# Up steps of the first tile split in pairs, and half of its second layer norm moved to ScalarE

## The diff under test

The gates of t0 stay one step each. Their high and low halves are made for two steps at a time, 128x512 elements in one instruction (`h0_hi_pair`, `h0_lo_pair`), after the gate of the step behind the pair; the buffers `full` become one tensor so that a pair is one access pattern. Weight casts 4 and 5 move from behind steps 2 and 3 to ahead of step 0 and behind the silu of step 1. LN2 of blocks 2 and 3 of t0 moves from VectorE (subtract, multiply) to ScalarE (Identity with scale rstd and bias -mean*rstd); VectorE makes that bias for both blocks in one small instruction (`shift_mid`). The second turn is made ahead of step 6 and not 5. The sums for the range check shrink accordingly.

```diff
--- before.py
+++ after.py
@@ -99,8 +99,8 @@
 
 
 
-        bad = sb("bad", [P, NWC + 4 * KH])
-        lo_sum = sb("lo_sum", [P, 4 * KH])
+        bad = sb("bad", [P, NWC + 3 * KH])
+        lo_sum = sb("lo_sum", [P, 3 * KH])
         bad_sum = sb("bad_sum", [P, 1])
         fine = sb("fine", [1, 1], I32)
 
@@ -114,11 +114,13 @@
         mean_var = sb("mean_var", [P, 4, J, 2])
         rstd = sb("rstd", [P, 4, J])
         y_shift = sb("y_shift", [P, 2, J])
+        mid_shift = sb("mid_shift", [P, J // 2])
         table_seed = sb("table_seed", [P, 1])
 
         x_op = sb("x_op", [P, KD, L])
         h_op = [sb(f"h{i}_op", [P, KH, L]) for i in range(3)]
-        full = [sb(f"full{i}", [P, L]) for i in range(UNIT_BUFS)]
+        full_all = sb("full", [P, UNIT_BUFS, L])
+        full = [full_all[:, i, :] for i in range(UNIT_BUFS)]
         b_rounded = full[1][0:B_PARTS, 0:D // 2].bitcast(BF16)
 
         ffn = [psum(f"ffn{i}") for i in range(4)]
@@ -164,6 +166,7 @@
         mid_ready = sem("mid_ready")
         y_shifted = sem("y_shifted")
         mid_settled = sem("mid_settled")
+        mid_shifted = sem("mid_shifted")
         ln2_out = sem("ln2_out")
         turn2_done = sem("turn2_done")
         x_hi = sem("x_hi")
@@ -230,6 +233,9 @@
         def half_cols(h):
             return slice(h * HL, (h + 1) * HL)
 
+        def pair_of(i, cols):
+            return full_all[:, i % UNIT_BUFS:i % UNIT_BUFS + 2, cols]
+
         def up_part(t, i):
 
             if t.par:
@@ -266,10 +272,10 @@
 
         STATS1, LN1 = 13, 14
         TURN1, DRIVE, SCAN, READOUT, Y, MID, LN2, TURN2, SETTLE = 4, 5, 5, 6, 6, 7, 8, 10, 11
-        SECOND_HALF = 5
-
-
-        UP_CASTS = {2: (4,), 3: (5,), 11: (6,), 12: (7,), 13: (8,), 14: (9,), 15: (10, 11)}
+        SECOND_HALF = 6
+
+
+        UP_CASTS = {11: (6,), 12: (7,), 13: (8,), 14: (9,), 15: (10, 11)}
         MIX_CASTS = {3: (12, 13), 4: (14, 15), 5: (16, 17), 6: (18, 19), 12: (20,), 13: (21,)}
         UP_CHECKS = {11: 0, 12: 1}
         MIX_CHECKS = ({3: 2, 4: 3, 11: 4, 12: 5, 13: 6, 14: 7}, {4: 8, 5: 9, 6: 10})
@@ -670,6 +676,12 @@
                     act.activation(state[:, :, 0:HL], ffn[3][:, :].rearrange("p (k n) -> p k n", k=KD),
                                    ACT.Copy).then_inc(drive_copied, 1)
 
+                def ln2_on_act(j):
+
+                    act.wait_ge(mid_shifted, exact + 1)
+                    act.activation(normed[:, j, :], x_mid[0][:, j, :], ACT.Identity, bias=mid_shift[:, j - J // 2:j - J // 2 + 1],
+                                   scale=rstd[:, 2, j:j + 1]).then_inc(ln2_out, 1)
+
                 def silu(t, i):
                     c, _, cols = up_part(t, i)
                     act.wait_ge(up_done, up_no(t, i))
@@ -681,6 +693,14 @@
                     act.activation(full[i % UNIT_BUFS][:, cols], up_banks(t, i)[0], ACT.Silu,
                                    scale=silu_scale[:, c:c + 1]).then_inc(silu_done, 1)
 
+                def h0_hi_pair(t, i):
+
+                    if exact:
+                        return
+                    c, seq, cols = up_part(t, i)
+                    act.wait_ge(h0_done, up_no(t, i + 1))
+                    act.activation(hi(h_op[0])[:, c:c + 2, seq], pair_of(i, cols), ACT.Copy).then_inc(h0_hi, 2)
+
                 def h0_hi_part(t, i):
                     if exact:
                         return
@@ -690,6 +710,14 @@
 
                 def up(t, i):
                     silu(t, i)
+                    if t.par == 0:
+                        if i == 1 and not exact:
+                            cast_w(CASTS_UP + 1)
+                        if i >= 2 and i % 2 == 0:
+                            h0_hi_pair(t, i - 2)
+                        if i == UP_STEPS[0] - 1:
+                            h0_hi_pair(t, i - 1)
+                        return
                     if i:
                         h0_hi_part(t, i - 1)
                     if i == UP_STEPS[t.par] - 1:
@@ -736,9 +764,13 @@
                 turn2_hi(t0, 0)
                 drive_copy()
                 if not exact:
+                    cast_w(CASTS_UP)
                     act.wait_ge(consts, 4)
                 for i in range(UP_STEPS[0]):
                     up(t0, i)
+                    if i == 2:
+                        for j in blocks_of(1):
+                            ln2_on_act(j)
                     if i == SECOND_HALF - 1:
                         turn2_hi(t0, 1)
                     for c in UP_CASTS.get(i, ()):
@@ -849,6 +881,13 @@
                     dve.scalar_tensor_tensor(out=y_shift[:, t.par, :], in0=mean_var[:, 1, :, 0], scalar=-1.0,
                                              in1=rstd[:, 1, :], op0=ALU.mult, op1=ALU.mult).then_inc(y_shifted, 1)
 
+                def shift_mid():
+
+                    dve.wait_ge(rstd_done[2], block_no(t0, J - 1))
+                    dve.scalar_tensor_tensor(out=mid_shift[:, :], in0=mean_var[:, 2, J // 2:J, 0], scalar=-1.0,
+                                             in1=rstd[:, 2, J // 2:J], op0=ALU.mult, op1=ALU.mult) \
+                        .then_inc(mid_shifted, 1)
+
                 def ln2(t, j):
                     normalise(2, t, j, normed, x_mid[t.par]).then_inc(ln2_out, 1)
 
@@ -879,8 +918,24 @@
                         dve.wait_ge(h0_hi, up_no(t, i))
                     split(h_op[0], (slice(None), c, seq), full[i % UNIT_BUFS][:, cols], 0, h0_split, lo_sum[:, i:i + 1])
 
+                def h0_lo_pair(t, i):
+                    c, seq, cols = up_part(t, i)
+                    dve.wait_ge(h0_done if exact else h0_hi, up_no(t, i + 1))
+                    part, src, total = (slice(None), slice(c, c + 2), seq), pair_of(i, cols), lo_sum[:, i // 2:i // 2 + 1]
+                    if exact:
+                        dve.tensor_scalar(h_op[0][part], src, 1.0, None, ALU.mult).then_inc(h0_split, 2)
+                    else:
+                        dve.scalar_tensor_tensor(out=lo(h_op[0])[part], in0=src, scalar=1.0, in1=hi(h_op[0])[part],
+                                                 op0=ALU.mult, op1=ALU.subtract, accum_out=total).then_inc(h0_split, 2)
+
                 def up(t, i):
                     h0(t, i)
+                    if t.par == 0:
+                        if i >= 2 and i % 2 == 0:
+                            h0_lo_pair(t, i - 2)
+                        if i == UP_STEPS[0] - 1:
+                            h0_lo_pair(t, i - 1)
+                        return
                     if i:
                         h0_lo(t, i - 1)
                     if i == UP_STEPS[t.par] - 1:
@@ -895,7 +950,7 @@
                         dve.tensor_scalar(hi(op)[part], full[n % UNIT_BUFS][:, :], 2.0 ** power, None,
                                           ALU.mult).then_inc(g_hi, 1)
                         dve.wait_ge(g_hi, mix_no(t, n))
-                    at = 2 * KH + n
+                    at = KH + n
                     split(op, part, full[n % UNIT_BUFS][:, :], power, mix_split[layer], lo_sum[:, at:at + 1])
 
                 def check_range(t):
@@ -979,8 +1034,7 @@
                     if i == 0:
                         mid_stage(t0, 3)
                     if i == 1:
-                        ln2(t0, 2)
-                        ln2(t0, 3)
+                        shift_mid()
                     if i == SECOND_HALF - 1:
                         x_lo(t0, 1)
                         shift_y(t0)
```

## The program it belongs to

```python
def reference(x, A, B, W, b, w1_w, w1_s, w2_w, w2_s, h1_w, h1_s, h2_w, h2_s, w3_w, w3_s):
    # x (16, 512, 256) f32; A (256,); B, W (256, 256); w1, w2 (1024, 256); h1, h2 (1024, 1024); w3 (256, 1024)
    def ln(x):   # eps 1e-5, over the last axis
        ...
    def attn(x):
        u = einsum('bld,nd->bln', x, B)
        h = associative_scan(h[t] = A * h[t-1] + u[t])      # along the sequence
        return einsum('bln,on->blo', h, W) + b
    def tlin(x, w, s):                                       # w is -1, 0 or 1
        return einsum('bsi,oi->bso', x, w) * s
    def ffn(x):
        h = silu(tlin(x, w1_w, w1_s)) * tlin(x, w2_w, w2_s)
        h = gelu(tlin(h, h1_w, h1_s), approximate=False)
        h = gelu(tlin(h, h2_w, h2_s), approximate=False)
        return tlin(h, w3_w, w3_s)
    x = x + ln(attn(ln(x)))
    return x + ln(ffn(ln(x)))
```

## The kernel as it stood

| | |
|---|---|
| median of three runs | 192.18 us (191.53 to 193.51) |
| the profiled execution | 191.61 us, span 189.7 us on its slowest core |
| spans of the 8 cores | 188.7 to 189.7 us |
| granted TensorE clock, mean | 0.986 to 0.992 |
| busy, share of the span | TensorE 94%, VectorE 68%, ScalarE 42%, GpSimd 14% |
| up stage of t0 on TensorE | 20.0 to 44.2 us, head mixes among it from 33.58 us |
| TensorE busy, 20 to 36 us | 14.2 of 16 us |
| TensorE busy, 36 to 46 us | 10.0 of 10 us |
| VectorE, ScalarE busy, 24 to 34 us | 9.1 and 9.2 of 10 us |

### Its profile

How to read it: one execution, slowest core, us unless ns; L and a number is a source line. 1 busy time by engine, 2 the same in 40 slices (tenths; PEclk the granted TensorE clock), 3 DMA queues, 4 the chain that set the end, 5 groups by cost and what they waited for, 6 DMA issues and landing times.

```text
span 189.7 us, 2718 instructions; the slowest of 8 cores (188.7 to 189.7 us)
## 1 busy us (share of the span) xinstructions
PE 178.8 (94%) x997; PEld 102.8 (54%) x997; DVE 129.7 (68%) x328; ACT 79.3 (42%) x130; POOL 26.5 (14%) x75
## 2 busy tenths in 40 slices
PE   7999978999999999999999999999999999999940
PEld 7877857565456744454446555544444444445830
DVE  2788789994399869848996445468899542332890
ACT  3246389767896511134537544621211211323100
POOL 2354440021000064400000000011300000000140
PEclk9999999999999999999999999999999999999995
DMA  5998999997000000000000000000000000000012
GB/s 153 254 314 253 250 323 299 349 345 294 2 3 0 0 0 2 3 0 0 0 0 3 0 0 0 0 3 28 28 28 29 0 3 0 0 0 0 5 60 60
DMA packets 3912, 14.67 MB, mean 77 GB/s; under 512 B 563, under 2 KB 1590, under 8 KB 2486
## 3 DMA queue, kind: packets, MB, share of 16 engines
q1 hardware_dynamic: 3888, 14.44, 24.3%
q10 hardware_dynamic: 6, 0.00, 0.0%
HBM read 13.39 MB, written 1.05 MB: 76 GB/s over the span
## 4 chain that ended last, share of the span: by engine, by line
PE 83%; DVE 10%; POOL 2%; issue 2%; ACT 1%; POOLq 0%; DVEq 0%
PE ffn L427 30%; PE ffn L428 30%; PE down L541 3%; DVE stats L782 2%; PE attn L427 2%; PE down L456 2%; PE down L428 2%; PE attn L428 2%; PE down L427 2%; DVE full L867 2%; PE attn L435 2%; PE down L531 2%; PE down L532 2%; POOL rstd L377 1%; DVE h_op L799 1%
## 5 line engine op out<-in xcount | busy, mean ns | idle before, releaser
L427 PE MATMUL ffn<-h_op,w_f 128*128 128x512 f16 x224 | 84.9, 379 | 0.0
L428 PE MATMUL ffn<-h_op,w_f 128*128 128x512 f16 x224 | 84.9, 379 | 0.0
L705 ACT ACTIVATE full<-ffn,mix_scale 128x512 f32<-128x512 f32 x28 | 19.2, 687 | 69.0 <-PE ffn L428 69.0
L895 DVE TENSOR_SCALAR h_op<-full 128x512 f16<-128x512 f32 x32 | 13.6, 424 | 34.0 <-ACT full L705 33.8
L428 PEld LDWEIGHTS ffn<-h_op,w_f 128*128 128x128 f16 x224 | 21.9, 98 | 26.1
L427 PEld LDWEIGHTS ffn<-h_op,w_f 128*128 128x128 f16 x224 | 21.9, 98 | 25.9
L799 DVE SCALAR_TENSOR_TENSOR h_op<-full,h_op 128x512 f16<-128x512 f32 (+1 forms) x56 | 34.3, 613 | 1.3
L427 PE MATMUL ffn<-x_op,w_f 128*128 128x256 f16 (+1 forms) x96 | 26.5, 308 | 0.6 <-DVE x_op L799 0.6
L428 PE MATMUL ffn<-x_op,w_f 128*128 128x256 f16 (+1 forms) x96 | 26.5, 308 | 0.0
L374 POOL TENSOR_TENSOR var_plus<-mean_var,eps 128x1 f32<-128x1 f32 x26 | 5.5, 213 | 149.2 <-DVE mean_var L784 149.0
L867 DVE SCALAR_TENSOR_TENSOR full<-ffn,gate_scale,full 128x256 f32<-128x256 f32 (+1 forms) x24 | 13.7, 572 | 10.6 <-ACT full L681 10.4
(11 more groups left out here) (106 smaller groups left out, 199.7 us busy)
## 6 DMA issues: line engine op xcount, KB each, us to landing
w_f<-w_dram SPq DMA_DIRECT2D x5, 1024.0 KB, 32.6
h_op<-w_dram SPq DMA_DIRECT2D x4, 1024.0 KB, 13.3
w_spare<-w_dram SPq DMA_DIRECT2D x2, 1024.0 KB, 23.6
x_io<-x_dram SPq DMA_DIRECT2D x4, 256.0 KB, 4.7
out_dram<-x_io SPq DMA_DIRECT2D x8, 128.0 KB, 1.9
bw_sb<-bw_dram SPq DMA_DIRECT2D x2, 256.0 KB, 5.6
rows_sb<-rows_dram SPq DMA_DIRECT2D x1, 256.0 KB, 17.4
cols_sb<-cols_dram SPq DMA_DIRECT2D x1, 17.0 KB, 6.3
```

What stands on the lines that cost most here:

```text
L427: pe.matmul(bank, w, hi(op)[:, k, cols], start=start, stop=False)
L428: return pe.matmul(bank, w, lo(op)[:, k, cols], start=False, stop=stop)
L705: act.activation(full[n % UNIT_BUFS][:, :], mix_bank(t, n)[:, :], ACT.Gelu, scale=mix_scale[:, layer, c:c + 1]).then_inc(gelu_done, 1)
L895: dve.tensor_scalar(hi(op)[part], full[n % UNIT_BUFS][:, :], 2.0 ** power, None, ALU.mult).then_inc(g_hi, 1)
```

## On the chip

New time over old: 1.0107, so slower.

The changed kernel takes 193.87 us (median of 20 runs, 193.2 to 196.0), the kernel before 192.17 us in 20 runs of its own. The ratio is 1.0107, with a 95% interval of 1.0089 to 1.0125: slower by 1.07%, about 2.05 us; the two medians differ by 1.70 us. The ratios leave out slow runs, in which a kernel took over 1.5% longer than in its fastest: one of the kernel before (223.89 us) and one of the four runs of the first experiment (197.96 us). The forecast was 192.4 us, from 191.2 to 193.4 us.

What follows compares the result with a forecast made beforehand. VectorE's chain to the first head mix was taken as the bound: 7.5 us of work and 0.9 us of idle from 25.4 us put the mix at 33.9 us, +0.3 us, hence 192.4 us, between 191.2 and 193.4 us.

Steps and rivals of the forecast that it cites:

- behind the up stage TensorE has no gap: TensorE is gapless from 36 us, so time moves only by how early it gets through the first tile's up stage.
- VectorE's low split gates the mix: First head mix: VectorE's chain from the last rstd ends at 33.53 us before the change, the mix starting at 33.58 us.
- about 2 us of idle at most: TensorE in the first tile's up stage: removing all its idle would gain about 2 us, about 1%, the ceiling.
- The size of the low split of a pair: VectorE, 128x512 low split: record of 0.69 us, less 0.08 overlap, so some 0.61 us for a pair.
- 7.5 us of work and 0.9 us of idle: VectorE from 25.4 us: this work and idle end the low split of pair 8, 9 near 33.8 us.
- about 0.15 us of idle per pair: VectorE's wait at each pair, as gates, ScalarE's cast and the low split follow one another.
- the mix 0.3 us later: First head mix: it starts at 33.9 us instead of 33.58, +0.3 us, and the rest shifts with it.
- the 1.41 us of their work: VectorE in the up stage: gates and low split of a pair cost 1.41 us instead of 1.50.
- priced at 0.40 us ahead of the mix: VectorE: the first head mix needs pair 8, 9, so gate 10 stands ahead of it, +0.40 us.
- the turn at 26.1 us: Second turn: ScalarE's two LN2 at 0.50 us come behind the shift, so it starts about 26.1 us, not 25.56.
- it gives nothing unless VectorE follows: One more up step ahead of the second turn fills TensorE's gap there, without gain unless VectorE follows.
- The forecast's strongest way out: Pairing's waits hide behind casts 4 and 5 (1.05 us each) taken out; up step 8 0.6 us sooner, time 191.4 us.

Runs made afterwards that it cites:

- the first experiment: The changed kernel with its pairs kept, but LN2 on VectorE and the casts and turn where they were before; time ratio 1.0154 to the kernel before.

## Afterwards

### Why the prediction was wrong

**The cause.** The kernel became 1.07% (about 2.05 us; by the medians 1.70 us) slower, and 1.70 us lie between the first up step and the first head mix, the matmul that first reads the halves of up step 8. Of these, 1.19 us are the wait of the first head mix for a pair: the mix needs the low half of up step 8, and since the change it comes only with that of step 9. With the pair 8, 9 alone made as two single steps again the first head mix came 1.19 us earlier (14.04 for 15.23 us after the first up step), and the later pairs cost nothing. The pairs of steps 0 to 7 cost 0.14 us, and the moves of LN2, casts and turn 0.37 us (measured with single steps throughout: 13.90 us against 13.53 us before). 0.37 + 0.14 + 1.19 = 1.70 us.

**What held.** It was said that behind the up stage TensorE has no gap, so that the time moves with the start of the first head mix: from there to the end of the last output matmul both kernels take 148.67 to 148.68 us. It was said that VectorE's low split gates the mix, and that about 2 us of idle at most could be won; the trace after has the mix waiting 1.27 us for just that split. The size of the low split of a pair (0.61 us of VectorE's time) was right as well: 30.63 to 31.24 us in the trace after.

**Which step failed.** The prediction let VectorE finish the low split of pair 8, 9 near 33.8 us, from 7.5 us of work and 0.9 us of idle, "about 0.15 us of idle per pair", and so put the mix 0.3 us later. The work was right, the idle was not. VectorE ended that split at 35.10 us. From 25.37 to 35.10 us are 9.73 us, about 7.6 us of them work: 2.1 us are idle, 1.2 us more than assumed. Of this idle, 0.5 us fall to each of the pairs 2, 3 and 6, 7 and 8, 9 (none to pair 4, 5, whose cast runs while VectorE splits the second half's `x_op`); two steps of up work in steps 6 to 9 take 1.93 us, not the 1.41 us of their work. The other 0.6 us are a wait that the forecast did not put on VectorE at all: the gate of step 3 waits for its silu, which stands behind the two LN2 on ScalarE. The forecast gave no working for its 0.15 us. These five rows of ScalarE and VectorE in the trace after show the cast of a pair, and the silu ahead of it, in line with VectorE's work:

```profile
33.17 0.08 DVE L928 DVE_READ_ACCUMULATOR h_op<-full,h_op 128x1 f32 x1
33.35 0.47 ACT L693 ACTIVATE full<-ffn,silu_scale 128x256 f32<-128x256 f32 x1 [0.54 <-DVE h_op L928]
33.74 0.63 ACT L702 ACTIVATE h_op<-full 128x512 f16<-128x512 f32 x1
33.85 0.48 DVE L906 SCALAR_TENSOR_TENSOR full<-ffn,gate_scale,full 128x256 f32<-128x256 f32 x1 [0.21 <-ACT full L693]
34.48 0.69 DVE L928 SCALAR_TENSOR_TENSOR h_op<-full,h_op 128x512 f16<-128x512 f32 x1
```

The low split of pair 6, 7 holds VectorE for 0.62 us, up to the reading of its accumulator at 33.17 us. From there it is 0.18 us to the silu of step 10, which writes into the buffer of step 6; 0.39 us for that silu; 0.74 us from the start of the cast of pair 8, 9 to the start of its low split: 1.93 us in all. In this round VectorE waits twice, 0.28 us ahead of gate 10 for its silu and 0.23 us ahead of the low split for the cast. With single steps the cast of 128x256 ran while VectorE was in the gate of the next step, and the low split found it done: in the chain of the kernel before, the gate stands at 32.78 us and the low split at 33.18 us, without a gap.

**The moves soften it.** With the pairs alone, and LN2, casts and turn where they had been, the first head mix came at 15.98 us, with the moves at 15.23 us: where there are pairs the moves give back 0.75 us, where there are none they cost 0.37 us. No run took the moves apart, but the rows of the two kernels say where it arises. The split of `x_op` comes at 9.38 us after the first up step with the pairs alone and at 9.57 us with the moves, the low split of pair 4, 5 at 11.37 and at 10.63 us. With the turn one step later, gate 5 runs ahead of the split of `x_op` and the cast of pair 4, 5 beside it; with the pairs alone both come behind it, and VectorE waits 0.5 us for the cast.

**The order is not to blame.** With the cast and the low split of a pair made right behind its second gate, the mix began at the same 15.23 us. There VectorE has nothing in its order between the second gate and the low split, and the split still starts 1.31 us after the gate, for the cast lies between; in the changed kernel the round through the freed buffer, with gate 10 ahead of the split, takes the same 1.31 us (33.17 to 34.48 us). So the gate of step 10, which the forecast priced at 0.40 us ahead of the mix, costs nothing by its place. What helps is to leave the awaited part unpaired.

**The second half's start.** The prediction put the turn at 26.1 us, and it came at 26.41 us; for up step 8 it gave no time, and that began 0.5 us later (10.30 for 9.78 us after the first up step). Making LN2 on ScalarE puts it in line with the silus: behind the shift come two LN2 at 0.41 and 0.59 us and only then the silu of step 3. With the moves alone and single steps the gate of step 3 so starts 0.74 us later than before. That is made good one step on, as gate 4 no longer waits 0.71 us for a silu behind a weight cast: it stands at 8.19 us after the first up step for 8.24 us before. What is left is the place of the second half's low split `x_op`: with the turn one step later, one more gate and low split of VectorE (0.74 us) come ahead of it, it starts 0.63 us later and up step 8 0.62 us later. This is read from the rows and was not tested alone. Before, TensorE waited 0.25 us for VectorE at the mix, so 0.37 of the 0.62 us reach it. One up step more ahead of the turn shortens TensorE's wait there from 0.98 to 0.50 us and moves it to up step 8 (0.61 to 1.22 us). The prediction had said of this step that it gives nothing unless VectorE follows, and that held; that it also puts work of VectorE ahead of the second half was not in its sum. LN2 on ScalarE did not cost a table load (1.28 us each): there are four before and four after. By the Trainium skill (ScalarE: Activation LUTs, Table sets: the hidden batching unit) identity is in every table set; the trace agrees.

**The other side.** The forecast's strongest way out, that the casts taken off the path let up step 8 start 0.6 us sooner, did not come: no kernel with the moved casts had up step 8 earlier than before. By the rows the casts gave back 0.7 us at gate 4, and LN2 on ScalarE had taken as much at gate 3.

**What stays open.** The 1.70 us explain the difference of the medians, and most of the 2.05 us of the ratio, whose interval reaches down to 1.71 us. Between the two stand above all three of the 20 runs of the changed kernel, at 195.3, 195.7 and 196.0 us: without them its mean lies 1.73 us above that of the kernel before. Each of them has one core 1.8 to 2.6 us longer than the median core, at a mean clock of 0.983 (in the run of 195.3 us), 0.988 and 0.985. With the pairs alone, where TensorE waits 2.19 us, a fall of the clock went with 1.67 us more on five cores, at mean clocks of 0.983 and 0.984; that such a fall also struck the first of these cores fits. The other two do not stand out, as cores of ordinary span had clocks of 0.985 to 0.988 too. A late start of the up stage could stand behind them as well: in the profiled execution core 4 began it 1.6 us later than the median core. No profile caught one of the three, and the cause stays open.

### What to carry to other kernels

Joining two steps into one instruction saves little work (here some 0.06 us of VectorE a pair, 1.41 for 1.47 us) and makes the first consumer wait for the second step and for the longer instructions of every engine in the chain. Do it only for parts on which no idle engine waits: all eight pairs cost 1.33 us, with the one that TensorE waited for left single the rest cost 0.14 us. When the work of one engine crosses to another and back, take the time of a round from start to start of the hand-overs in the trace, not from the sum of one engine's work. And when a turn is moved behind one more step, look at what that step puts ahead of the awaited part on the other engines: here one more gate and low split, 0.74 us, stood ahead of the second half.

### What the runs showed of the hardware

Unexpected was that the granted clock can fall behind a wait of TensorE and cost most of its length again. With the pairs alone, after an idle of 2.19 us (1.17 us of idle stood some 6 us ahead of it), the granted clock fell from 1.00 to 0.50 (1.2 GHz for 2.4 GHz) about 0.7 us after work had begun again and rose again near 40.3 us; that cost 1.67 us, on five cores of eight; the other three kept their clock with the same waits, so the wait alone does not decide it. After waits of 1.22 and 1.27 us in the changed kernel the granted clock stayed 1.00 on all eight cores from 30 to 45 us. The Trainium skill (TensorE: Matmul & The Clock Gate, What's actually happening) tells of such a gate with these two clocks, whose transition depends on when the matmuls land; that cores of one run differ here agrees with it.

A hand-over between ScalarE and VectorE took 0.02 to 0.10 us in these traces: 0.10 us from the end of a pair's cast to VectorE's low split (34.38 to 34.48 us), 0.09 us from the end of the accumulator's reading to ScalarE's silu (33.26 to 33.35 us), 0.02 us from the end of the shift to ScalarE's LN2 (25.73 to 25.75 us).
